# Causal mask of a multi-query attention added by VectorE, per head together with the maximum, in place of a TensorE product into the score bank

## Chip, cores, metric

One core of one Trainium2 chip runs the whole program in one launch. The metric is device microseconds of that core, from runs of the same built program; lower is better.

## What is computed

A decoder of four layers over 16 sequences of 128 tokens, width 128, each layer an attention, a cross attention and a feed-forward part with a normalisation behind each. Only the first part bears on the change: a multi-query attention with 8 heads of width 128, one shared key and one shared value.

```
q = (x @ Wq + bq).reshape(B, T, 8, 128).transpose(0, 2, 1, 3) + pe
k, v = split(x @ Wkv + bkv);  k = k + pe
scores = einsum('bhqd,bkd->bhqk', q, k) / sqrt(128)
scores = where(tril, scores, finfo.min)
attn = einsum('bhqk,bkd->bhqd', softmax(scores), v)
x = layernorm(x + attn.reshape(B, T, 1024) @ Wo)
```

## The kernel before

The program is two loops, `LOOP_A` with eight parts of the decoder and `LOOP_C` with four. All state stays in SBUF. Each part goes over the 16 sequences, called steps, and each step is cut into units. For the multi-query part (kind `mqa`, layer `L0_attn`) a step has two units of four heads; a unit's scores are one PSUM bank of 128 queries by 4 times 128 keys. That makes 32 units.

`Plan` gives each unit a slot in a common time line, and every engine walks the slots in order and issues what is due. The leads for `mqa` are 3 slots for the scores (TensorE), the maximum (VectorE) and the exponential (ScalarE), 2 for the reciprocal (VectorE) and the division by the row sum (GpSimd), 0 for the transposes (`second`, TensorE) and their copy to SBUF (`back`, VectorE), and -1 for the product with the values. So while a unit's scores are made, the unit three places ahead of it in the line is transposed. All engines queue in order; semaphores link them.

The names that the prediction uses, by line:

- L970 and L972, L973: projections of a step, two banks of queries (q0 and q1) and one of key and value. They share banks 6 and 7 in turn with the output product and with the transpose of the state.
- L1101: TensorE's mask product, identity (bf16) times a table of 0 and -1e30, 512 columns, which opens the score bank. L1104: four products of queries and keys that add to it.
- L1126: the four transposes of a unit's probabilities, L1187: the product with the values, L1229: the output product of a step, eight products into one bank, called y below. L1241: the transpose of a finished step's state.
- L1508: VectorE's negated maximum over the whole score bank, four rows of 128 in one instruction. L1329: ScalarE's exponential from the bank, one head at a time, with that negated maximum as bias and the row sum as a second output.
- L1546: VectorE's copy of the transposes. L1539: reciprocal of the row sums. L1419: it adds the position table to q0 or q1 while moving them to SBUF (called a take). L1421 and L1422: the same for key and value. L1591 to L1597: residual sum and statistics of a step, L1602: the normalisation. L1706: GpSimd's division.

Within a pair of slots VectorE's order is: residual and statistics, maximum, copy, reciprocal, key and value, normalisation, and then maximum, copy, reciprocal, take of q0, take of q1. TensorE's y comes behind the projections q0 and q1 and writes the bank that q0 had, so it waits for the take of q0.

Of the kernel before, what the change touches and what calls it, by code (L numbers as in the profile page):

```python
# [11 lines left out]
ALU = mybir.AluOpType  # L12
# [3 lines left out]
B, S, D = 16, 128, 128  # L16
# [7 lines left out]
PB = 8  # L24
# [72 lines left out]


CONTEXT_LEAD = 20
PT_ACT = {"h8": (3,), "h8p": (3,), "h8r": (1, 2, 3)}  # L100


# [23 lines left out]
class Plan:  # L126
# [88 lines left out]
    def closes(self, m):  # L215

        s, i = self.units[m]
        return i == 3 if self.kind(s) in H8 else i % 2 == 1 if self.kind(s) in ("h64c", "h64m") else True

    def later(self, what, s):  # L220

# [404 lines left out]
def decoder_kernel(nc, dram, out, cols):  # L626
    ctx = ExitStack()
    with ctx:
# [6 lines left out]
        def part(tensor, pack, name):  # L635
            a, n = cols[pack][name]
            return tensor[:, a:a + n]
# [17 lines left out]
        sems = {n: sem("body_" + n) for n in body_names}  # L655
# [8 lines left out]
        const = sb("const", [P, sum(n for _, n in cols["const"].values())])  # L664
# [91 lines left out]
        def run_loop(tag, plan, w, scope, last_loop, given, ffn, down=None, space=None, wide_q=None, wide_k=None):  # L756
# [8 lines left out]
            negmax = sb(tag + "negmax", [P, PB, 4], scope=scope)  # L765
            rsum = sb(tag + "rsum", [P, PB, 4], scope=scope)
# [25 lines left out]
            else:  # L792
# [8 lines left out]
                Q8 = ends[:, 0:3072].rearrange("p (a h k) -> p a h k", a=3, h=8)  # L801
# [4 lines left out]
                K8 = sb(tag + "k8", [P, 3, S], scope=scope)  # L806
# [124 lines left out]
            with nc.Block() as block:  # L931
# [15 lines left out]
                def _(pe):  # L947
# [80 lines left out]
                    def scores(n):  # L1028
                        s, i, kind, b = plan.unit(n)
                        if kind in H8 + ("h64c", "h64m") and i % 2:  # L1030
                            return
                        bank = bank_of("scores", n)
# [26 lines left out]
                        if i == 0:  # L1059
# [11 lines left out]
                            if kind == "ffn":  # L1071
# [1 line left out]
                                    weights(pe, s)  # L1073
                                    wait_once(pe, kept["fc_ready"], 3)
                                state_t_ready(pe, s)
                        mask = plan.layer(s).mask
                        if kind == "mqa":
                            wait_once(pe, tables_ready, 1)
                        if kind in H8:
# [21 lines left out]
                            pe.matmul(bank[:, :], ident_b[:, :], causal_b[:, :, :].rearrange("p a k -> p (a k)"), start=True, stop=False)  # L1101
                        if kind == "mqa":
                            for j in range(4):
                                mm = pe.matmul(bank[:, j * S:(j + 1) * S], Q8[:, plan.ring(s, 3), 4 * i + j, :], K8[:, plan.ring(s, 3), :], start=False, stop=j == 3)  # L1104
                        elif kind == "moe":
                            for j in range(4):
                                c = (2 * i + j % 2) * P
                                mm = pe.matmul(bank[:, j * S:(j + 1) * S], W(s, "gate_w" if j < 2 else "up_w")[:, c:c + P], XT[:, b, :], start=True, stop=True)  # L1108
                        elif kind == "ffn":
                            for j in range(2):  # L1110
                                c = (2 * i + j) * P
                                mm = pe.matmul(bank[:, j * S:(j + 1) * S], fc1[:, c:c + P], XT[:, b, :], start=True, stop=True)
# [150 lines left out]
                def _(act):  # L1263
# [48 lines left out]
                    def front(n):  # L1312
                        s, i, kind, b = plan.unit(n)
                        if kind in SOFTMAX:
                            heads, width = (2, 256) if kind == "h64m" else (4, WINDOW) if kind == "h8p" else (4, S)
                            if kind not in STAGES["moved"]:
                                probs_free(act, n)
                            if kind == "h64c":

                                act.wait_ge(sems["moved"], plan.count("moved", n))  # L1320
                                act.activation(Pb[:, n % PB, :], Pb[:, n % PB, :], ACT.Exp).then_inc(sems["exp_done"], 1)
                                return
                            act.wait_ge(sems["negmax_ready"], plan.count("negmax", n))
                            for j in range(heads):
                                p = Pb[:, n % PB, j * width:(j + 1) * width]
                                if kind in STAGES["moved"]:
                                    op = act.activation(p, p, ACT.Exp, bias=negmax[:, n % PB, j:j + 1], accum_out=rsum[:, n % PB, j:j + 1])  # L1327
                                else:
                                    op = act.activation(p, bank_of("scores", n)[:, j * width:(j + 1) * width], ACT.Exp,  # L1329
                                                        bias=negmax[:, n % PB, j:j + 1], accum_out=rsum[:, n % PB, j:j + 1])  # L1330
                            op.then_inc(sems["exp_done"], 1)
                        elif kind == "moe":
                            if i == 0 and b == 0:
                                weights(act, s)
                            act.wait_ge(sems["scores_ready"], plan.count("scores", n))
                            if n >= 3 and plan.unit(n - 3)[2] == "moe":
                                wait_once(act, sems["gate_done"], plan.count("gate", n - 3))
                            for j in range(2):
                                op = act.activation(HS[:, n % 3, j, :], bank_of("scores", n)[:, j * S:(j + 1) * S], ACT.Silu,  # L1339
                                                    bias=W(s, "gate_b")[:, 2 * i + j:2 * i + j + 1])  # L1340
                            op.then_inc(sems["silu_done"], 1)
                        elif kind == "ffn":
                            act.wait_ge(sems["scores_ready"], plan.count("scores", n))
                            hidden_free(act, n)
                            for j in range(2):
                                op = act.activation(H[:, n % PB, j, :], bank_of("scores", n)[:, j * S:(j + 1) * S], ACT.Silu,
                                                    bias=W(s, "fc1_b")[:, 2 * i + j:2 * i + j + 1])
                            op.then_inc(sems["silu_done"], 1)
# [54 lines left out]
                def _(dve):  # L1403
# [84 lines left out]
                    def front(n):  # L1488
                        s, i, kind, b = plan.unit(n)
                        bank = bank_of("scores", n)  # L1490
                        if kind in STAGES["moved"]:
                            probs_free(dve, n)
                        if kind in STAGES["negmax"]:
                            heads = 2 if kind == "h64m" else 4
                            dve.wait_ge(sems["scores_ready"], plan.count("scores", n))
                            of = heads_view(bank[:, :], heads)
                            if kind in STAGES["moved"]:

                                of = heads_view(Pb[:, n % PB, 0:wide(kind)], heads)
                                if kind == "h8p":  # L1500
                                    wait_once(dve, near_in, 32)
                                    add = near[:, :, :].rearrange("p (e u) k -> p u e k", e=4)[:, i, :, :]
                                else:
                                    wait_once(dve, sems["keymask_ready"], attended(s, "h64m") + 1)
                                    add = over(key_mask[:, b % MASK_RING, :, :].rearrange("p a k -> p (a k)"), heads)
                                dve.tensor_tensor(of, heads_view(bank[:, 0:wide(kind)], heads), add, ALU.add).then_inc(sems["moved"], 1)  # L1506
                                dve.wait_ge(sems["moved"], plan.count("moved", n))
                            dve.tensor_reduce(negmax[:, n % PB, 0:heads], of, axis=AX.X, op=ALU.max, negate=True).then_inc(sems["negmax_ready"], 1)  # L1508
                        elif kind == "h64c":
                            wait_once(dve, sems["keymask_ready"], 1)  # L1510
                            dve.wait_ge(sems["scores_ready"], plan.count("scores", n))
                            dve.tensor_scalar(Pb[:, n % PB, :], bank[:, :], -5.0, clip_hi[:, b:b + 1], ALU.max, ALU.min).then_inc(sems["moved"], 1)
                        elif kind == "moe":
                            dve.wait_ge(sems["silu_done"], plan.count("silu", n))
                            hidden_free(dve, n)
                            for j in range(2):
                                op = dve.scalar_tensor_tensor(H[:, n % PB, j, :], bank[:, (2 + j) * S:(3 + j) * S], W(s, "up_b")[:, 2 * i + j:2 * i + j + 1],  # L1517
                                                              HS[:, n % 3, j, :], ALU.add, ALU.mult)
                            op.then_inc(sems["gate_done"], 1)
# [394 lines left out]
```

## Time and profile before

| | |
|---|---|
| runs, us | 1821.96, 1825.95, 1826.14 (median 1825.95) |
| the profiled execution's own time | 1828.74 us, its span 1826.9 us |
| busy share of the span | TensorE 91%, VectorE 78%, ScalarE 66%, GpSimd 40% |
| multi-query stage | first mask product at 13.0 us, last at 144.6 us |
| mean granted TensorE clock | 0.948 |

A span is the time from the first to the last instruction of the profiled execution. A busy share is the time in which an engine had an instruction in work; a matmul's row also holds its way through the array, so the distance from one matmul's start to the next is what it takes from TensorE. The timeline merges neighbouring instructions of one kind (x8, x16); TensorE takes a product of f32 operands in two instructions. In brackets stands what ended an idle time.

### The profile page before, as it was taken

The numbers are of one execution on the slowest core, as the hardware profiler recorded it, in microseconds if no ns is written. First come the engines' busy times: TensorE is split into PE (matmuls) and PEld (weight loads), VectorE is DVE, ScalarE is ACT, GpSimd is POOL, SyncE is SP. The second block draws the span as 40 slices with busy tenths as digits, with TensorE's granted clock in tenths as the row PEclk, the third lists the DMA queues.
The fourth block names the chain that finished last, engine by engine and source line by source line (L and its number), as shares of the span: only waits on it lengthen the run. The fifth ranks groups of instructions, "written<-read, shape, count | busy, mean of one in ns | idle before, by whom it ended". The sixth has DMA issues, their size and how long they took to land. (4 is left out here: it accounts for less than half of the span.)

```text
span 1826.9 us, 41714 instructions
## 1 busy us (share of the span) xinstructions
PE 1658.0 (91%) x14733; PEld 1219.8 (67%) x14795; DVE 1423.5 (78%) x3950; ACT 1212.3 (66%) x4785; POOL 738.6 (40%) x927
## 2 busy tenths in 40 slices
PE   8999999999899998789999997528988999999998
PEld 7886568999655665246678886215556766777667
DVE  5666887777888888988857776878998777777765
ACT  3447996665799994159954443726986676666676
POOL 2235881000466883147710000025765434434446
PEclk9999999999877997799999999759999999999999
DMA  9000000000000000000000001100000000000000
GB/s 297 1 1 2 2 2 2 1 2 2 2 2 2 2 2 1 1 1 2 2 1 2 2 2 52 61 0 1 2 2 1 1 1 1 1 1 1 1 1 25
DMA packets 11678, 22.28 MB, mean 12 GB/s; under 512 B 5200, under 2 KB 8528, under 8 KB 10832
## 3 DMA queue, kind: packets, MB, share of 16 engines
q1 hardware_dynamic: 11472, 19.61, 3.3%
q8 instruction: 120, 1.97, 0.5%
q14 instruction: 86, 0.70, 0.1%
HBM read 18.55 MB, written 1.05 MB: 11 GB/s over the span
## 5 line engine op out<-in xcount | busy, mean ns | idle before, releaser
L1706 POOL TENSOR_TENSOR a_probs<-a_probs,a_rinv 128x512 f32<-128x512 f32 (+1 forms) x288 | 271.8, 945 | 178.5 <-DVE a_rinv L1539 174.8
L1329 ACT ACTIVATE a_probs<-bank,a_negmax 128x128 f32<-128x128 f32 x896 | 324.7, 430 | 18.8 <-DVE a_negmax L1508 18.7
L1706 POOL TENSOR_TENSOR c_probs<-c_probs,c_rinv 128x512 f32<-128x512 f32 x192 | 200.0, 1042 | 208.8 <-DVE c_rinv L1539 205.5
L1742 POOL TENSOR_TENSOR a_rstd<-a_ve,neg_half 128x1 f32<-128x1 f32 x128 | 70.2, 548 | 500.7 <-DVE a_ve L1597 500.5
L1329 ACT ACTIVATION_READ_ACCUMULATOR a_probs<-bank,a_negmax 128x1 f32 x896 | 236.5, 272 | 0.0
L1126 PEld LDWEIGHTS bank<-const,a_probs 128*128 128x128 f32 x1024 | 118.4, 146 | 114.1 <-issue 92.7
L1126 PE MATMUL bank<-const,a_probs 128*128 128x128 f32 x1024 | 178.7, 294 | 0.2
L1508 DVE TENSOR_REDUCE a_negmax<-bank 128x4 f32<-128x512 f32 x224 | 152.0, 680 | 22.2 <-PE bank L1097 18.1
L1546 DVE COPY a_probs_t<-bank 128x512 f32<-128x512 f32 (+1 forms) x192 | 118.6, 617 | 27.8 <-PE bank L1126 27.7
L1108 PE MATMUL bank<-state_t,w_L_ffn 128*128 128x128 f32 x1024 | 136.1, 276 | 0.0
L1327 ACT ACTIVATE c_probs<-c_probs,c_negmax 128x256 f32<-128x256 f32 x256 | 126.9, 502 | 0.0
L1126 PE MATMUL bank<-const,c_probs 128*128 128x128 f32 x768 | 124.3, 285 | 1.7 <-ACT c_probs_t L1356 1.6
L1108 PEld LDWEIGHTS bank<-state_t,w_L_ffn 128*128 128x128 f32 x1024 | 125.3, 193 | 0.2
L1126 PEld LDWEIGHTS bank<-const,c_probs 128*128 128x128 f32 x768 | 83.6, 142 | 51.3 <-issue 27.8
L1356 ACT ACTIVATE c_probs_t<-bank 128x512 f32<-128x512 f32 x176 | 105.3, 599 | 14.6 <-PE bank L1126 14.6
L1097 PE MATMUL bank<-a_kz,a_qk 32*128 32x512 f32 x384 | 111.2, 656 | 0.5 <-ACT a_probs L1329 0.2
L1517 DVE SCALAR_TENSOR_TENSOR a_ends<-bank,w_L_ffn,a_ends 128x128 f32<-128x128 f32 x256 | 77.2, 344 | 37.4 <-ACT a_ends L1339 37.4
L1339 ACT ACTIVATE a_ends<-bank,w_L_ffn 128x128 f32<-128x128 f32 x256 | 76.5, 370 | 36.8 <-PE bank L1108 36.0
L1374 ACT ACTIVATE c_ot<-bank 128x256 f32<-128x256 f32 x64 | 24.5, 384 | 109.7 <-PE bank L1207 109.7
L1329 ACT ACTIVATE c_probs<-bank,c_negmax 128x128 f32<-128x128 f32 x256 | 91.2, 386 | 2.4 <-DVE c_negmax L1508 2.4
L1508 DVE TENSOR_REDUCE c_negmax<-c_probs 128x2 f32<-128x512 f32 x128 | 87.8, 686 | 4.4
L1506 DVE TENSOR_TENSOR c_probs<-bank,c_key_mask 128x512 f32<-128x512 f32 x128 | 87.3, 682 | 0.3
(273 smaller groups left out, 4372.7 us busy)
## 6 DMA issues: line engine op xcount, KB each, us to landing
w_L_ffn<-in_L_ffn SPq DMA_DIRECT2D x1, 3184.0 KB, 20.5
w_L_xattn<-in_L_xattn SPq DMA_DIRECT2D x1, 2050.0 KB, 8.7
w_L_attn<-in_L_attn SPq DMA_DIRECT2D x3, 512.0 KB, 5.7
w_L_xattn<-in_L_xattn SPq DMA_DIRECT2D x1, 1536.0 KB, 8.6
ctx_t<-in_ctxT SPq DMA_DIRECT2D x1, 1024.0 KB, 12.3
ctx<-in_ctx SPq DMA_DIRECT2D x1, 1024.0 KB, 11.9
out<-state SPq DMA_DIRECT2D x16, 64.0 KB, 1.6
state_t<-in_xT SPq DMA_DIRECT2D x1, 768.0 KB, 9.0
```

Of the source, the lines that this page charges most:

```text
L1097: pe.matmul(bank_of("scores", m)[:, :], QK[group, plan.ring(s, 2), 0, :], Kz[group, plan.ring(s, 2), :, :].rearrange("p j k -> p (j k)"), ...
L1108: mm = pe.matmul(bank[:, j * S:(j + 1) * S], W(s, "gate_w" if j < 2 else "up_w")[:, c:c + P], XT[:, b, :], start=True, stop=True)
L1126: mm = pe.transpose(bank[:, j * S:(j + 1) * S], Pb[:, n % PB, j * S:(j + 1) * S], ident)
L1327: op = act.activation(p, p, ACT.Exp, bias=negmax[:, n % PB, j:j + 1], accum_out=rsum[:, n % PB, j:j + 1])
L1329: op = act.activation(p, bank_of("scores", n)[:, j * width:(j + 1) * width], ACT.Exp, bias=negmax[:, n % PB, j:j + 1], accum_out=rsum[:, n ...
L1339: op = act.activation(HS[:, n % 3, j, :], bank_of("scores", n)[:, j * S:(j + 1) * S], ACT.Silu, bias=W(s, "gate_b")[:, 2 * i + j:2 * i + j ...
L1356: act.activation(PT[:, n % PT_RING, 0:wide(kind)], bank_of("second", n)[:, 0:wide(kind)], ACT.Copy).then_inc(sems["pt_act"], 1)
L1506: dve.tensor_tensor(of, heads_view(bank[:, 0:wide(kind)], heads), add, ALU.add).then_inc(sems["moved"], 1)
L1508: dve.tensor_reduce(negmax[:, n % PB, 0:heads], of, axis=AX.X, op=ALU.max, negate=True).then_inc(sems["negmax_ready"], 1)
L1517: op = dve.scalar_tensor_tensor(H[:, n % PB, j, :], bank[:, (2 + j) * S:(3 + j) * S], W(s, "up_b")[:, 2 * i + j:2 * i + j + 1], HS[:, n % ...
L1546: dve.tensor_copy(PT[:, n % PT_RING, 0:wide(kind)], bank_of("second", n)[:, 0:wide(kind)]).then_inc(sems["pt_dve"], 1)
L1706: pool.tensor_tensor(p, p, along(rinv[:, n % PB, 0:heads], wide(kind) // heads), ALU.mult).then_inc(sems["norm_done"], 1)
```

## The change

For the layers in `MASKED_BY_DVE` (only `L0_attn`) TensorE no longer writes the mask into the bank. Each product of L1104 opens and closes its own quarter of the bank. In place of one maximum over the bank VectorE issues, per head, one instruction that adds the head's scores and the f32 mask table, negates the sum, writes it back over the scores in PSUM, and keeps the minimum of it, which is the negated maximum. ScalarE's exponential reads the negated sum with scale -1.

```diff
+MASKED_BY_DVE = ("L0_attn",)
...
+    def masked_by_dve(self, s):
+
+        return self.layer(s).mask == "causal" and self.layer(s).name in MASKED_BY_DVE
...
-                        mask = plan.layer(s).mask
+                        mask = None if plan.masked_by_dve(s) else plan.layer(s).mask
...
-                                mm = pe.matmul(bank[:, j * S:(j + 1) * S], Q8[:, plan.ring(s, 3), 4 * i + j, :], K8[:, plan.ring(s, 3), :], start=False, stop=j == 3)
+                                mm = pe.matmul(bank[:, j * S:(j + 1) * S], Q8[:, plan.ring(s, 3), 4 * i + j, :], K8[:, plan.ring(s, 3), :], start=mask != "causal", stop=mask != "causal" or j == 3)
...
-                                                        bias=negmax[:, n % PB, j:j + 1], accum_out=rsum[:, n % PB, j:j + 1])
+                                                        scale=-1.0 if plan.masked_by_dve(s) else 1.0, bias=negmax[:, n % PB, j:j + 1], accum_out=rsum[:, n % PB, j:j + 1])
...
+                            if plan.masked_by_dve(s):
+                                for j in range(heads):
+                                    op = dve.tensor_tensor_reduce(of[:, j, :], of[:, j, :], part(const, "const", "causal"), scale=-1.0, scalar=3.0e38, op0=ALU.add, op1=ALU.min,
+                                                                  accum_out=negmax[:, n % PB, j:j + 1])
+                                op.then_inc(sems["negmax_ready"], 1)
+                                return
                             dve.tensor_reduce(negmax[:, n % PB, 0:heads], of, axis=AX.X, op=ALU.max, negate=True).then_inc(sems["negmax_ready"], 1)
```

TensorE's queue behind y, before (`a_ends` holds the queries, `a_k` the keys, `body_exp_done` counts the exponentials that free a score bank):

```order
L1229 MATMUL bank<-w_L_attn,a_ot 128x128 x7
L1101 MATMUL bank<-causal_b,ident_b 128x512 [waits body_exp_done]
L1104 MATMUL bank<-a_k,a_ends 128x128 x4
L1187 MATMUL bank<-a_probs_t,a_v 128x512 [waits body_pt_dve]
L1126 MATMUL bank<-const,a_probs 128x128 [waits body_norm_done]
```

and the same place now (lines stand 5 further down):

```order
L1234 MATMUL bank<-w_L_attn,a_ot 128x128 x7
L1109 MATMUL bank<-a_k,a_ends 128x128 [waits body_exp_done]
L1109 MATMUL bank<-a_k,a_ends 128x128 x3
L1192 MATMUL bank<-a_probs_t,a_v 128x512 [waits body_pt_dve]
L1131 MATMUL bank<-const,a_probs 128x128 [waits body_norm_done]
```

The mask product is gone and its wait stands at the first product of the scores; nothing else has moved.

VectorE's queue from the statistics of a step to its next maximum, before:

```order
L1597 TENSOR_SCALAR a_ve<-a_mv 128x1 [waits body_chain_dve]
L1508 TENSOR_REDUCE a_negmax<-bank 128x4 [waits body_scores_ready]
L1546 COPY a_probs_t<-bank 128x512 [waits body_second_ready]
L1539 RECIPROCAL a_rinv<-a_rsum 128x4 [waits body_exp_done]
L1421 SCALAR_TENSOR_TENSOR a_k<-bank,kpe 128x128 [waits body_proj_ready]
L1422 COPY a_v<-bank 128x128
L1602 TENSOR_SCALAR state<-a_r,a_mv,a_rstd 128x128 [waits body_rstd_ready]
```

and now, from the third head of the unit on (ISA is the listing's name for the new instruction and for what comes with it):

```order
L1515 ISA bank,a_negmax<-bank,const 128x128
L1515 ISA a_negmax 128x1
L1515 ISA bank,a_negmax<-bank,const 128x128
L1515 ISA a_negmax 128x1
L1557 COPY a_probs_t<-bank 128x512 [waits body_second_ready]
L1550 RECIPROCAL a_rinv<-a_rsum 128x4 [waits body_exp_done]
L1426 SCALAR_TENSOR_TENSOR a_k<-bank,kpe 128x128 [waits body_proj_ready]
L1427 COPY a_v<-bank 128x128
L1613 TENSOR_SCALAR state<-a_r,a_mv,a_rstd 128x128 [waits body_rstd_ready]
```

One instruction has become eight in the same place: each head is a pass over 128 columns and a read of the accumulator into one column of `a_negmax`. No wait was added between them, and the order of the rest stands.

## Rows read from the trace of the kernel before

**Rows 1.** Busy time by stretch: PE, PEld, DVE, ACT, POOL, then granted clock, DMA, GB/s

```profile
32.00:142.00 110.00, 108.86 (x793) 94.64 (x805) 75.48 (x179) 52.94 (x231) 33.62 (x38) 1.00 0.12 31
280.00:290.00 10.00, 8.56 (x94) 7.67 (x93) 5.33 (x20) 7.39 (x20) 0.55 (x1) 1.00 0.01 2
```

**Rows 2.** Timeline of TensorE over one step: start us, us, instructions

```profile
75.50 2.05 PE L1229 MATMUL bank<-w_L_attn,a_ot 128*128 128x128 f32 x16
77.39 0.38 PE L1101 MATMUL bank<-causal_b,ident_b 128*128 128x512 bf16 x1
77.60 1.05 PE L1104 MATMUL bank<-a_k,a_ends 128*128 128x128 f32 x8
...
79.35 0.60 PE L1126 MATMUL bank<-const,a_probs 128*128 128x128 f32 x4
...
80.24 0.27 PE L1241 MATMUL bank<-const,state 128*128 128x128 f32 x1
80.56 1.05 PE L1104 MATMUL bank<-a_k,a_ends 128*128 128x128 f32 x8
...
82.31 0.60 PE L1126 MATMUL bank<-const,a_probs 128*128 128x128 f32 x4
82.75 1.95 PE L970 MATMUL bank<-state_t,w_L_attn 128*128 128x128 f32 x16
84.59 2.05 PE L1229 MATMUL bank<-w_L_attn,a_ot 128*128 128x128 f32 x16
```

**Rows 3.** Timeline of VectorE over the same step

```profile
77.59 0.29 DVE L1591 TENSOR_TENSOR a_r<-bank,state 128x128 f32<-128x128 f32 x1 [1.25 <-PE bank L1229]
...
78.46 0.15 DVE L1597 TENSOR_SCALAR a_ve<-a_mv 128x1 f32<-128x1 f32 x1
78.69 0.69 DVE L1508 TENSOR_REDUCE a_negmax<-bank 128x4 f32<-128x512 f32 x1
79.99 0.69 DVE L1546 COPY a_probs_t<-bank 128x512 f32<-128x512 f32 x1 [0.61 <-PE bank L1126]
80.60 0.17 DVE L1539 RECIPROCAL a_rinv<-a_rsum 128x4 f32<-128x4 f32 x1
80.68 0.26 DVE L1421 SCALAR_TENSOR_TENSOR a_k<-bank,kpe 128x128 f32<-128x128 f32 x1
80.86 0.28 DVE L1422 COPY a_v<-bank 128x128 f32<-128x128 f32 x1
81.06 0.91 DVE L1602 TENSOR_SCALAR state<-a_r,a_mv,a_rstd 128x128 f32<-128x128 f32 x1
81.89 0.68 DVE L1508 TENSOR_REDUCE a_negmax<-bank 128x4 f32<-128x512 f32 x1
82.95 0.69 DVE L1546 COPY a_probs_t<-bank 128x512 f32<-128x512 f32 x1 [0.39 <-PE bank L1126]
83.56 0.17 DVE L1539 RECIPROCAL a_rinv<-a_rsum 128x4 f32<-128x4 f32 x1
83.85 0.69 DVE L1419 TENSOR_TENSOR a_ends<-bank,qpe 128x512 f32<-128x512 f32 x1
```

**Rows 4.** Waits of TensorE from 32 to 142 us: us in total, times, longest

```profile
PE bank L1229 <- DVE a_ends L1419: 0.5, 2, 0.3
```

**Rows 5.** Timeline of VectorE: the first step's residual sum and the thirteenth's

```profile
32.30 0.29 DVE L1591 TENSOR_TENSOR a_r<-bank,state 128x128 f32<-128x128 f32 x1 [1.32 <-PE bank L1229]
...
142.13 0.29 DVE L1591 TENSOR_TENSOR a_r<-bank,state 128x128 f32<-128x128 f32 x1 [2.14 <-PE bank L1229]
```

**Rows 6.** Line L1101: its weight loads, one per mask product, ns min/median/max, first and last start

```profile
L1101 PEld LDWEIGHTS bank<-causal_b,ident_b x32: 96/99/151, 13.0 to 144.6; 128*128 128x128 bf16 x32
```

**Rows 7.** Timeline of ScalarE: one head's exponential with its accumulator read, and the next

```profile
80.39 0.20 ACT L1329 ACTIVATION_READ_ACCUMULATOR a_probs<-bank,a_negmax 128x1 f32 x1
80.48 0.37 ACT L1329 ACTIVATE a_probs<-bank,a_negmax 128x128 f32<-128x128 f32 x1
80.73 0.21 ACT L1329 ACTIVATION_READ_ACCUMULATOR a_probs<-bank,a_negmax 128x1 f32 x1
80.83 0.37 ACT L1329 ACTIVATE a_probs<-bank,a_negmax 128x128 f32<-128x128 f32 x1
```

## The prediction

> **What bounds the kernel now.** The mask products lie between 13.0 and 144.6 us, 32 of them [rows 6], so only the multi-query stage is at stake, some 7% of the time. I read first the busy time by stretch: from 32 to 142 us TensorE is busy for 108.86 of 110 us at a granted clock of 1.00, VectorE for 75.48, ScalarE for 52.94 and GpSimd for 33.62 [rows 1]. Then the list of TensorE's waits: in those 110 us it waited 0.5 us in all, always y for the take of q0 by VectorE [rows 4]. TensorE sets the pace, and VectorE is the only engine that it ever waits for. That is where the change moves work to, so the third view is the timeline of one step on both engines [rows 2, 3].
>
> In that step y starts at 75.50 and the next y at 84.59: 9.09 us per step [rows 2]. Over twelve steps, from the residual sum at 32.30 to that at 142.13, the mean is 109.83/12 = 9.15 us [rows 5]. I count times from the start of y, 75.50 being zero. TensorE: first transposes 3.85, second transposes 6.81, q0 and q1 from 7.25, next y 9.09. VectorE: residual 2.09, statistics done and first maximum 3.19, copy 4.49, second maximum 6.39, copy 7.45, take of q0 8.35, which ends at 9.04, and y follows 0.05 later [rows 3]. So the two engines already touch: the take of q0 ends just as y is due. Both copies wait, 0.61 and 0.39 us, for the transposes. These waits, with the pause ahead of the take of q0, are the cover for longer maxima.
>
> **What TensorE loses.** From a mask product's start to that of the products behind it is 77.60 - 77.39 = 0.21 us [rows 2]. (The record of the step's second one is missing; the distance from L1241 at 80.24 to L1104 at 80.56 has room for it.) Two per step make 0.42 us; 32 make 6.7 us, and this is the most that the change can give. The table in bf16 is still made for later layers. The wait for the freed bank moves to the first score product, which comes at the same place.
>
> **What VectorE gains.** Per unit one maximum, 0.68 to 0.69 us [rows 3], gives way to four passes of 128 columns and four accumulator reads. No row of before shows either. For the pass the nearest rows are other 128-column instructions that read PSUM: L1421 takes 0.26, L1422 0.28, L1591 0.29 us; I take 0.28. Writing to PSUM has no row, and I give it no price of its own. For the read the nearest row on this engine is L1597, one column, 0.15 us [rows 3].
>
> What matters is the distance from start to start. L1421 starts at 80.68, lasts 0.26, and L1422 starts 0.18 later; the reciprocal lasts 0.17 and is followed 0.08 later [rows 3]. An instruction with no wait in front starts about 0.09 us before the end of the one ahead. A pass then costs 0.19 and a read 0.07, so 0.26 a head. ScalarE has the same construction: exponential at 80.48, its accumulator read 0.25 later, while the exponential lasts 0.37, and the next head 0.10 behind the read [rows 7]; there a read adds 0.10, not 0.07. By that, 0.29 a head. I write T for the time from the first pass to the moment at which the copy can start: 4 x 0.26 = 1.04 by the one, 4 x 0.29 = 1.16 by the other. I take 1.14, nearer to the second, since that one is an accumulator read. The bounds are 1.04, and 4 x (0.28 + 0.15) = 1.72 where nothing overlaps.
>
> The Trainium skill speaks against this change: VectorE: DVE Perf Modes, section "The DRAIN you can't avoid", says that the next VectorE instruction does not start until the pipe of the one before is empty, and its section "Rules for kernel authors" advises fewer instructions rather than fused ones. The trace agrees only in part: L1422 starts 0.08 us before L1421's row ends. By that rule T would be the upper bound, and the outcome the second rival.
>
> **The new step.** With 0.21 us taken out ahead of the first transposes and 0.42 ahead of the second, and a start of the first pass at 3.12 (the statistics' last instruction starts at 78.46 and is over 0.15 later):
> - copy 1 starts at the later of 4.49 - 0.21 = 4.28 and 3.12 + T;
> - the second pass follows 1.90 later, as before (79.99 to 81.89; the normalisation's 0.91 in it is kept, since nothing that I see shortens it);
> - copy 2 at the later of 7.45 - 0.42 = 7.03 and that plus T;
> - the take of q0 at the later of 8.35 - 0.42 = 7.93 and copy 2 + 0.61 + 0.08 (copy to reciprocal, reciprocal to the next);
> - the next y 0.74 behind that, as 83.85 to 84.59.
>
> With T = 1.14: copy 1 at 4.28, second pass 6.18, copy 2 at 7.32, take 8.01, y at 8.75. The step is 0.34 us shorter. T up to 1.06 gives 8.67, the full 0.42; above 1.16 the loop runs through VectorE alone and the step is 3.12 + 1.90 + 0.69 + 0.74 + 2T = 6.45 + 2T. It breaks even at T = 1.32. So 0.08 us a head, which no row of before settles, lies between the whole gain and none.
>
> **What else moves.** ScalarE gets a unit's maximum later by about 0.5 us, but with a lead of three slots; its 52.94 us in 110 leave room [rows 1]. GpSimd's division hangs on the reciprocal, which keeps its place. Before the first y, TensorE runs six mask products that give at most 1.3 us, while VectorE's extra 0.45 us a unit delays the takes; I enter 0.4 us of gain. Behind 142 us the last units overlap with the next part; nothing is entered. The exponential's scale costs nothing, since it is an operand of the same instruction. The clock stays at 1.00: even a TensorE that is busy 8.56 us in 10 kept it [rows 1].
>
> **The sum.** 12 x 0.34 + 0.4 = 4.5 us. The profiled execution took 1828.74 us, 2.8 above the median of the runs shown; it would take 1824.2, and on the median's scale 1825.95 - 4.5 = 1821.5 us.
>
> **The rivals.**
> 1. VectorE is hidden altogether, T at most 1.06. For it: the small instructions of the trace follow each other 0.08 apart. Against it: ScalarE's accumulator read. Then 12 x 0.42 + 1.0 = 6.0 us, and the time is 1820.0. Chance 0.22.
> 2. Slower: the instructions do not overlap, because each read has to wait for its pass and each pass for the read ahead, T = 1.72, or the pass into PSUM is slow to the same effect. The step is 6.45 + 3.44 = 9.89 us, 0.80 longer, with y waiting for the take of q0 in every step; 12 x 0.80 + 1.5 at the start = 11.1 us, 1837.0. It is slower than before by over 0.3% from about T = 1.52 on (12 x 0.40 + 0.7 = 5.5). For it: this is an accumulator that the following instruction must read complete. Against it: ScalarE's read starts 0.12 us before its exponential's row ends. Chance 0.22.
> 3. Only the read waits for its pass, then the next follows closely: 0.28 + 0.07 = 0.35 a head, T = 1.40, a step of 9.25, 12 x 0.16 + 0.4 = 2.3 us lost, 1828.3. TensorE's saving becomes a wait of y. Chance 0.18.
>
> **How the numbers follow.** My forecast, T between 1.06 and 1.32, has 0.38. About 0.3% (5.5 us) is what a measurement of this kernel can tell from no change. Faster by more than that, below 1820.5, needs the first rival, nearly whole, or the edge of the forecast: 0.25. Slower by more, above 1831.4, is the second rival: 0.22. The rest, 0.53, is within. The range goes from the most that TensorE can give, 1825.95 - 6.7 = 1819.2, rounded down to 1819.0, to the second rival's 1837.0, since the cases at either end have about a fifth of the chance each.
>
> **What would show it.** Right: in the stage L1508 gives way to rows of about 0.28 and 0.15 us, eight in 1.1 to 1.2 us from first start to the copy; the distance between residual sums falls to about 8.75 us; y waits for the take of q0 by under 0.2 us, and the copies hardly wait for the transposes. The first rival shows in steps of 8.67 us with copies still waiting. The second shows in passes and reads whose rows do not overlap and in y waiting over a microsecond per step. What would make the prediction wrong is a pass that takes much more than 0.29 us, which PSUM as a destination could bring, or a change of the time outside the first 150 us.

## The result, and the profile after

| | before | changed |
|---|---|---|
| median of 20 runs each, us | 1825.53 | 1820.51 |
| lowest to highest, us | 1820.55 to 1830.56 | 1814.85 to 1827.31 |
| ratio, 95% interval | | 0.9973 [0.9962, 0.9983] |
| the profiled execution's own time, us | 1828.74 | 1820.31 |

The changed kernel is 5.0 us or 0.27% faster; 4.5 us were forecast. That is less than the 0.3% which the prediction names as what a measurement can tell from no change, though the interval lies wholly below 1.

The page's first part, for the changed kernel: busy us, share of the span, instructions.

```profile
PE 1649.9 (91%) x14763; PEld 1210.4 (67%) x14763; DVE 1432.7 (79%) x4174; ACT 1215.3 (67%) x4785; POOL 739.8 (41%) x927
```

VectorE has 224 instructions more than the 3950 of the page before: 32 maxima left, 128 passes and 128 accumulator reads came. Its busy time grew by 9.2 us, and TensorE's fell from 1658.0 by 8.1. Neither number is the gain; that is read from the stage.

Busy time by stretch, changed kernel, columns as in [rows 1]:

```profile
32.00:142.00 110.00, 109.05 (x817) 94.40 (x816) 86.38 (x365) 58.81 (x250) 35.77 (x40) 1.00 0.12 32
```

TensorE is as full as before, VectorE fuller by 11 us. The bound has not moved. The same step as in [rows 2], TensorE's timeline in the changed kernel (lines stand 5 further down: y is L1234):

```profile
71.34 2.05 PE L1234 MATMUL bank<-w_L_attn,a_ot 128*128 128x128 f32 x16
...
73.23 1.06 PE L1109 MATMUL bank<-a_k,a_ends 128*128 128x128 f32 x8
...
74.98 0.60 PE L1131 MATMUL bank<-const,a_probs 128*128 128x128 f32 x4
...
75.98 1.06 PE L1109 MATMUL bank<-a_k,a_ends 128*128 128x128 f32 x8
...
77.73 0.60 PE L1131 MATMUL bank<-const,a_probs 128*128 128x128 f32 x4
78.17 1.95 PE L975 MATMUL bank<-state_t,w_L_attn 128*128 128x128 f32 x16
80.01 2.05 PE L1234 MATMUL bank<-w_L_attn,a_ot 128*128 128x128 f32 x16
```

From y to y it is 80.01 - 71.34 = 8.67 us, where [rows 2] have 9.09. The first transposes come at 3.64 behind y and the second at 6.39 (3.85 and 6.81 before): 0.21 and 0.42 earlier, the two mask products exactly. TensorE pays nothing back.

VectorE's timeline of this step, which answers to [rows 3]:

```profile
74.30 0.15 DVE L1608 TENSOR_SCALAR a_ve<-a_mv 128x1 f32<-128x1 f32 x1
74.37 0.29 DVE L1515 CUSTOM_DVE_ANT_0 bank<-bank,const 128x128 f32<-128x128 f32 x1
74.58 0.14 DVE L1515 DVE_READ_ACCUMULATOR2_ANT a_negmax<- 128x1 f32 x1
74.58 0.33 DVE L1515 CUSTOM_DVE_ANT_0 bank<-bank,const 128x128 f32<-128x128 f32 x1
74.83 0.14 DVE L1515 DVE_READ_ACCUMULATOR2_ANT a_negmax<- 128x1 f32 x1
...
75.33 0.14 DVE L1515 DVE_READ_ACCUMULATOR2_ANT a_negmax<- 128x1 f32 x1
75.62 0.69 DVE L1557 COPY a_probs_t<-bank 128x512 f32<-128x512 f32 x1 [0.15 <-PE bank L1131]
...
77.52 0.29 DVE L1515 CUSTOM_DVE_ANT_0 bank<-bank,const 128x128 f32<-128x128 f32 x1
...
78.48 0.13 DVE L1515 DVE_READ_ACCUMULATOR2_ANT a_negmax<- 128x1 f32 x1
78.48 0.68 DVE L1557 COPY a_probs_t<-bank 128x512 f32<-128x512 f32 x1
...
79.26 0.69 DVE L1424 TENSOR_TENSOR a_ends<-bank,qpe 128x512 f32<-128x512 f32 x1
```

Read the starts. Each accumulator read starts together with the next pass, and the last one together with the copy, where that does not wait. A pass into the bank takes 0.25 us from start to start, the first of four 0.21, and a read has no place of its own in the queue. T, from the first pass to when the copy can start, is 78.48 - 77.52 = 0.96 us. The first copy still waits, 0.15 us.

All passes and reads of the program (line L1515, ns min/median/max):

```profile
L1515 DVE CUSTOM_DVE_ANT_0 bank<-bank,const x128: 285/326/334, 12.8 to 139.8; 128x128 f32<-128x128 f32 x128
L1515 DVE DVE_READ_ACCUMULATOR2_ANT a_negmax<- x128: 131/141/144, 13.0 to 140.0; 128x1 f32 x128
```

Waits from 30 to 142 us, changed kernel, of TensorE (the list answers to [rows 4]) and below of VectorE for the transposes; the second fence has VectorE's for the transposes in the kernel before:

```profile
PE bank L1234 <- DVE a_ends L1424: 0.5, 2, 0.3
PE bank L1234 <- ACT a_ot L1373: 0.4, 1, 0.4
...
DVE a_probs_t L1557 <- PE bank L1131: 1.7, 11, 0.2
```

```profile
DVE a_probs_t L1546 <- PE bank L1126: 11.8, 24, 0.6
```

TensorE does not wait more for VectorE than before. What the longer maxima took is VectorE's own wait for the transposes: 1.7 us remain of 11.8 in the same window.

**How the two profiled executions differ by 8.4 us.** More than the change parts them. The first projections, before's row and then the changed kernel's:

```profile
9.60 3.78 PE L970 MATMUL bank<-state_t,w_L_attn 128*128 128x128 f32 x16 [0.86 <-DVE a_ends L1419]
```

```profile
9.68 2.05 PE L975 MATMUL bank<-state_t,w_L_attn 128*128 128x128 f32 x16 [0.86 <-DVE a_ends L1424]
```

The same 16 matmuls took 3.78 and 2.05 us. It goes by the execution and not by the kernel: the changed kernel profiled a second time (after_again) has 3.78 as well. (The granted clock of 9 to 11.5 us reads 1.00 in all three, so it does not show the cause.) So I compare before with that execution. The first and the thirteenth residual sum of after_again:

```profile
32.43 0.29 DVE L1602 TENSOR_TENSOR a_r<-bank,state 128x128 f32<-128x128 f32 x1 [1.32 <-PE bank L1234]
...
137.14 0.29 DVE L1602 TENSOR_TENSOR a_r<-bank,state 128x128 f32<-128x128 f32 x1 [2.15 <-PE bank L1234]
```

104.71 us for twelve steps against 109.83 [rows 5]: 5.1 us. The first sum is 0.13 later, the one behind the thirteenth is at 144.31 against 149.73, 5.4 us earlier, and the first matmul of the next big part, the experts, at 266.9 against 272.3, again 5.4 (before's line, then that of after_again):

```profile
272.28 1.06 PE L1108 MATMUL bank<-state_t,w_L_ffn 128*128 128x128 f32 x8
```

```profile
266.87 1.06 PE L1113 MATMUL bank<-state_t,w_L_ffn 128*128 128x128 f32 x8
```

The change's gain is complete by 150 us and reaches the experts undiminished.

The start hides a cost. In after_again the first projections begin at 9.88 us and in before at 9.60, since the weights that the program's first matmul waits for came 0.23 us later. From there to the first residual sum it is 22.55 us against 22.70, so 0.15 us is gained, though six mask products have gone; two executions of one kernel differ there by 0.35 (below). TensorE waits there for takes, which stand behind the passes in VectorE's queue; in before no score product waits so (TensorE's timeline of after_again):

```profile
18.46 1.16 PE L1109 MATMUL bank<-a_k,a_ends 128*128 128x128 f32 x8 [0.40 <-DVE a_ends L1424]
...
23.52 1.13 PE L1109 MATMUL bank<-a_k,a_ends 128*128 128x128 f32 x8 [0.35 <-DVE a_ends L1424]
```

The two waits grow with T: they are 0.78 and 1.09 us in e5_two_whole_bank (T = 1.33) and 1.31 and 1.99 in e4_eight_passes (T = 1.80), both below.

### The profile page after: what moved, and what is told of

Same layout as the page of the kernel before. It is cut to its first block and busy times, and to the rows that moved or that the text cites. A ratio compares the mean times of both kernels' runs of the same rounds, so it can differ in the third digit from the quotient of the medians.

```text
span 1818.4 us, 41936 instructions
## 1 busy us (share of the span) xinstructions
PE 1649.9 (91%) x14763; PEld 1210.4 (67%) x14763; DVE 1432.7 (79%) x4174; ACT 1215.3 (67%) x4785; POOL 739.8 (41%) x927
## 5 line engine op out<-in xcount | busy, mean ns | idle before, releaser
L1519 DVE TENSOR_REDUCE a_negmax<-bank 128x4 f32<-128x512 f32 x192 | 130.1, 679 | 18.4 <-PE bank L1102 18.3
```

## The experiments

Three groups of four kernels have the kernel before beside them: e1_both_masks, e2_no_mask, e4_eight_passes and e5_two_whole_bank at 1826.57 us (23 runs); x_all_units, x_two_units, l2_two_units and both_two_units at 1825.89 (28); after_again, no_mask_again, x_two_again and x_first_units at 1828.17 (14). A mean step is a twelfth of the distance from the first residual sum to the thirteenth; before has 9.15 us, the changed kernel 8.73.

### Masks on both engines

```diff
-                        mask = None if plan.masked_by_dve(s) else plan.layer(s).mask
+                        mask = plan.layer(s).mask
```

TensorE's mask product is back beside VectorE's passes, so the mask is added twice.

> The changed kernel with TensorE's mask product put back: the mask is added twice, which changes no result. Theory (TensorE sets the step, VectorE's four passes of T = 0.95 us lie inside its waits): the step is TensorE's old one, 9.09 us, and the time that of the kernel before, 1825.5 us within 2; the copies of the transposes still wait for TensorE. Rival (the passes sit on the path and cost something that the removed product hides): the step is longer than 9.09 us, by up to 2 x (0.95 - 0.61) = 0.7 us, and the time up to 8 us above the kernel before.

1828.94 us, ratio 1.0015 [1.0003, 1.0027]. The steps are 9.09 us and their mean 9.15, as before (two residual sums):

```profile
40.04 0.29 DVE L1602 TENSOR_TENSOR a_r<-bank,state 128x128 f32<-128x128 f32 x1 [1.25 <-PE bank L1234]
49.13 0.29 DVE L1602 TENSOR_TENSOR a_r<-bank,state 128x128 f32<-128x128 f32 x1 [1.25 <-PE bank L1234]
```

In the steps VectorE's added work alone costs nothing, and the gain of the change there is TensorE's. The steps do not explain the 2.4 us above before. The start can hold 0.4 of it: the first residual sum is 21.33 us behind the first projections, which took 2.05; with 3.78 it would be 23.06, against 22.70 before, and two matmuls of TensorE wait 0.41 and 0.27 us there for takes of VectorE. Where the other 2 us lie stays open.

### No mask at all

```diff
-                        mask = plan.layer(s).mask
+                        mask = None if kind == "mqa" else plan.layer(s).mask
```

This is the kernel before without the causal mask of the multi-query attention: TensorE's saving without VectorE's work. (The edit also lets the score products open and close their banks, as in the change.)

> The kernel before without the mask product and with its one maximum per unit; the causal mask of the multi-query part is left out. Theory: VectorE's passes are free in the changed kernel, so this one has the same step, 8.67 us, and the same time, 1820.5 us within 2. Rival (the passes cost part of the gain): this one is faster than the changed kernel, a step under 8.6 us, by 1 us or more over the stage.

> The kernel before without mask product and with one maximum per unit, once more; the causal mask of the multi-query part is left out. What is open: its first median lay 2.7 us below the changed kernel's of another session, while the steps of both were 8.67 us. Theory (VectorE's passes are free, and the difference came from the clock in later parts and between sessions): the same time as the changed kernel beside it, within 2 us. Rival (the passes cost something outside the steps): 2 to 3 us below the changed kernel again.

1817.84 us, 0.9958 [0.9941, 0.9975], and as no_mask_again 1819.46, 0.9949 [0.9934, 0.9963], beside 1820.79, 0.9965 [0.9952, 0.9978], of the changed kernel. The mean step is 8.73 us in all three, a single one 8.67 (two residual sums of no_mask_again):

```profile
84.20 0.29 DVE L1591 TENSOR_TENSOR a_r<-bank,state 128x128 f32<-128x128 f32 x1 [1.25 <-PE bank L1229]
92.87 0.29 DVE L1591 TENSOR_TENSOR a_r<-bank,state 128x128 f32<-128x128 f32 x1 [1.25 <-PE bank L1229]
```

So in the steps the passes cost nothing. At the start they do: from the first projections, which took 3.78 us in all three, to the first residual sum it is 22.20 us in e2_no_mask and 21.85 in no_mask_again, against 22.55 in after_again. That is 0.35 to 0.70 us, once, and about what the two waits of 0.40 and 0.35 us above amount to. The experts begin at 266.8 in no_mask_again and 266.9 in after_again only because the first projections of no_mask_again began 0.65 us later. The medians differ by 1.3 us, with intervals that overlap.

What moves single executions by such amounts is shown by the same stretch in the two profiles of this one kernel, e2_no_mask and then no_mask_again (the attention of the second layer, that the edits don't touch; the number behind the last engine is the granted clock):

```profile
470.00:590.00 120.00, 103.47 (x1186) 62.97 (x1190) 108.92 (x358) 116.17 (x656) 79.50 (x123) 0.86 0.01 2
```

```profile
470.00:590.00 120.00, 109.37 (x1153) 65.96 (x1154) 106.11 (x352) 113.84 (x642) 77.00 (x120) 0.76 0.01 2
```

The clock there was 0.86 once and 0.76 once. Hence single profiles are compared at the stage, and whole kernels by medians.

> The changed kernel once more, beside the next ones on one chip. Theory: steps of 8.67 us; ratio to the kernel before 0.997 within 0.001.

### Eight passes a unit

```diff
+                                probs_free(dve, n)
+                                for j in range(4):
+                                    dve.tensor_tensor_reduce(Pb[:, n % PB, j * S:(j + 1) * S], of[:, j, :], part(const, "const", "causal"), scale=-1.0, scalar=3.0e38, op0=ALU.add, op1=ALU.min,
+                                                             accum_out=extra_max[:, n % 4, j:j + 1])
```

Four passes more per unit, into SBUF instead of the bank; their maxima are not used.

> The changed kernel with four more passes and reads per unit ahead of the four (their results go where the exponential writes later, and are not used). T becomes about 1.9 us. Theory (the loop y, statistics, passes, copy, normalisation, passes, copy, take of q0, y): the step is 6.36 + 2T = 10.2 us, y waits for the take of q0 over a microsecond per step, and the time is 12 x 1.5 + 1 to 3 = 19 to 21 us above the changed kernel, about 1841 us. Rival (VectorE's queue has its slack elsewhere and only its sum counts): VectorE's sum per step is below TensorE's 8.67, the step stays under 9.2 us and the time under 1828.

1842.77 us, 1.0088 [1.0072, 1.0105]. VectorE's timeline of one unit:

```profile
77.98 0.29 DVE L1517 CUSTOM_DVE_ANT_0 a_probs<-bank,const 128x128 f32<-128x128 f32 x1
78.19 0.08 DVE L1517 DVE_READ_ACCUMULATOR2_ANT a_extra_max<- 128x1 f32 x1
78.19 0.29 DVE L1517 CUSTOM_DVE_ANT_0 a_probs<-bank,const 128x128 f32<-128x128 f32 x1
...
78.83 0.30 DVE L1520 CUSTOM_DVE_ANT_0 bank<-bank,const 128x128 f32<-128x128 f32 x1
...
79.04 0.33 DVE L1520 CUSTOM_DVE_ANT_0 bank<-bank,const 128x128 f32<-128x128 f32 x1
79.29 0.14 DVE L1520 DVE_READ_ACCUMULATOR2_ANT a_negmax<- 128x1 f32 x1
...
79.78 0.69 DVE L1562 COPY a_probs_t<-bank 128x512 f32<-128x512 f32 x1
```

T is 79.78 - 77.98 = 1.80 us, and the copy waits for nothing. A pass into SBUF takes 0.21 us from start to start, and so does the first of the four into the bank (78.83 to 79.04); the three behind it take 0.25. TensorE's waits from 30 to 142 us:

```profile
PE bank L1235 <- DVE a_ends L1425: 9.2, 10, 1.0
```

Nine of these waits are 1.00 us each: y waits for the take of q0, as the second rival said. The step is 9.98 us in most places, from one residual sum to the next, where the prediction's 6.45 + 2T gives 10.05. In the changed kernel the first pass starts at 3.03 behind y and not at 3.12, since it begins 0.07 behind the last statistic; with that the loop is 6.36 + 2T = 9.96. Twelve steps cost 120.34 - 109.83 = 10.5 us and the start 4.8 (first residual sum at 37.07 against 32.30).

### Two instructions over the whole bank

```diff
...
-                                for j in range(heads):
-                                    op = dve.tensor_tensor_reduce(of[:, j, :], of[:, j, :], part(const, "const", "causal"), scale=-1.0, scalar=3.0e38, op0=ALU.add, op1=ALU.min,
-                                                                  accum_out=negmax[:, n % PB, j:j + 1])
+                                link(dve.tensor_tensor(of, of, over(part(const, "const", "causal"), heads), ALU.add))
+                                op = dve.tensor_reduce(negmax[:, n % PB, 0:heads], of, axis=AX.X, op=ALU.max, negate=True)
```

`link` puts a wait between the two instructions, and the exponential's scale goes back to 1.

> The mask added by VectorE over the whole bank in one instruction in place, then the old maximum over the bank, with a wait between. Theory: each takes 0.69 us, the second starts after the first has ended, so T is about 0.69 + 0.05 + 0.61 = 1.35 us, and the step 6.36 + 2.7 = 9.06 us: no gain over the kernel before, 1825 us within 2. Rival (what counts is that TensorE does less, not T): step 8.67 us and 1820.5 us.

1825.95 us, 0.9997 [0.9983, 1.0012]. VectorE's timeline of one unit, and TensorE's waits from 30 to 142 us:

```profile
79.94 0.69 DVE L1514 TENSOR_TENSOR bank<-bank,const 128x512 f32<-128x512 f32 x1
80.66 0.69 DVE L1515 TENSOR_REDUCE a_negmax<-bank 128x4 f32<-128x512 f32 x1
81.27 0.68 DVE L1556 COPY a_probs_t<-bank 128x512 f32<-128x512 f32 x1
...
PE bank L1234 <- DVE a_ends L1424: 2.9, 11, 0.7
```

T = 81.27 - 79.94 = 1.33, the step 8.98; 6.36 + 2.66 = 9.02. So a second value of T lies on the line. Twelve steps gain 109.83 - 108.41 = 1.4 us, the first residual sum comes 1.7 later (0.66 of it since the first projections did), and the whole is no change. Two instructions with a wait between them, instead of eight, are the slower form here.

### The same move in the other causal parts

The layers `L0_xattn` and `L2_attn` have four units a step, and TensorE adds their mask with a product into each bank too. (So it does in `L3_attn`, which was not tried.) First all four units of `L0_xattn` are moved, then only two of a step, numbers 1 and 3 or 0 and 2; the same pair is then tried in `L2_attn`:

```diff
-MASKED_BY_DVE = ("L0_attn",)
+MASKED_BY_DVE = {"L0_attn": (0, 1), "L0_xattn": (1, 3)}
...
-        return self.layer(s).mask == "causal" and self.layer(s).name in MASKED_BY_DVE
+        return self.layer(s).mask == "causal" and i in MASKED_BY_DVE.get(self.layer(s).name, ())
...
+                                    if plan.masked_by_dve(s, i + m - n):
+                                        continue
                                     pe.matmul(bank_of("scores", m)[:, :], ident_b[:, :], causal_b[:, :, :].rearrange("p a k -> p (a k)"), start=True, stop=False)
```

All units of `L0_xattn` are moved in x_all_units, (1, 3) for `L0_xattn` in x_two_units and x_two_again, (0, 2) in x_first_units; (1, 3) for `L2_attn` alone beside `L0_attn` in l2_two_units, and for both in both_two_units.

> The changed kernel with the causal mask of the first cross attention (64 units, step 7.50 us in the changed kernel's trace) also added by VectorE. Theory (a part gains where VectorE has room for 0.34 us more per unit): in that stage VectorE is already busy 68.9 of 80 us, 6.5 us per step, and four units add 4 x (0.95 - 0.61) = 1.4; the step becomes 7.5 to 7.9 us, and the time is that of the changed kernel or up to 6 us above. Rival (each removed product of 0.21 us counts, as in the multi-query part): step 6.65 to 7.2 us, 5 to 13 us below the changed kernel.

> The same, but only the second unit of each pair of the first cross attention is masked by VectorE. Theory: TensorE 7.5 - 0.43 = 7.1, ScalarE 76.66/80 x 7.5 = 7.2 and VectorE 6.5 + 0.7 = 7.2 us per step meet; the step is about 7.2 us, 14 steps x 0.3 = 4 us below the changed kernel, some 9 us below the kernel before. Rival (in-order waits between the three eat it): step 7.5 us, the changed kernel's time.

> The changed kernel with the second unit of each pair of the first cross attention masked by VectorE, once more. Theory: its step there is 7.28 us against 7.50, 13 x 0.22 = 2.9 us below the changed kernel beside it, ratio to the kernel before 0.9955. Rival (the first difference was chance): the changed kernel's time within 1 us.

> The same with the first unit of each pair instead of the second. Theory (room counts, not which unit): step 7.28 us and the same time as with the second units. Rival (the place in VectorE's queue counts, as the first unit's maximum stands ahead of the statistics or the takes): step above 7.4 us.

> The changed kernel with the second unit of each pair of the third layer's self attention (step 7.77 us in the changed kernel's trace) also masked by VectorE. Theory: TensorE 7.77 - 0.43 = 7.34, ScalarE 0.966 x 7.77 = 7.5, VectorE 0.85 x 7.77 + 0.7 = 7.3 us; the step is 7.5 us, 14 x 0.26 = 3.6 us below the changed kernel. Rival (ScalarE, which also copies three of four transposes there, sets the step already): 7.77 us and no change.

> Both of these at once. Theory: the gains are in separate stretches and add, about 7.5 us below the changed kernel, 12 to 13 us below the kernel before (ratio 0.993). Rival: as their single runs show none, none here.

| kernel | us | ratio to before | step there, us (changed kernel) |
|---|---|---|---|
| x_all_units | 1823.62 | 0.9987 [0.9977, 0.9997] | 7.66 (7.50) |
| x_two_units | 1817.46 | 0.9958 [0.9944, 0.9973] | 7.28 (7.50) |
| x_two_again | 1818.43 | 0.9951 [0.9937, 0.9965] | 7.27 |
| x_first_units | 1818.82 | 0.9954 [0.9940, 0.9968] | 7.28 |
| l2_two_units | 1825.69 | 0.9998 [0.9985, 1.0011] | 7.92 (7.77) |
| both_two_units | 1818.73 | 0.9966 [0.9953, 0.9979] | 7.27 and 7.92 |

Busy time from 190 to 250 us in the cross attention, first the changed kernel, then x_all_units with TensorE's main wait from 180 to 270 us, then x_two_units with the same:

```profile
190.00:250.00 60.00, 59.53 (x557) 36.14 (x556) 51.66 (x140) 57.76 (x303) 48.64 (x57) 1.00 0.01 2
```

```profile
190.00:250.00 60.00, 52.67 (x515) 34.97 (x515) 58.65 (x353) 55.90 (x288) 46.73 (x55) 0.97 0.01 2
PE bank L1205 <- DVE a_vm L1438: 11.1, 12, 1.1
```

```profile
190.00:250.00 60.00, 57.80 (x559) 35.41 (x551) 58.04 (x264) 59.09 (x311) 50.15 (x59) 1.00 0.01 2
PE bank L1236 <- ACT a_ot L1377: 2.5, 8, 0.4
```

With all units moved, VectorE is busy for 58.65 of 60 us, TensorE waits 11.1 us in 90, some 0.9 a step, for the values that VectorE spreads (`a_vm`), and the step is longer than it was. With two moved, TensorE is down by 1.7 us, VectorE at 58.04, ScalarE at 59.09, and the step is 0.22 us shorter; TensorE's waits are now for ScalarE. (0, 2) gives the same as (1, 3): of a pair it does not matter which unit is moved. In `L2_attn` the same half move makes the step 0.15 us longer. TensorE's timeline there, the transposes of the state in l2_two_units:

```profile
876.11 0.30 PE L1248 MATMUL bank<-const,state 128*128 128x128 f32 x1 [0.39 <-DVE state L1615]
...
884.03 0.30 PE L1248 MATMUL bank<-const,state 128*128 128x128 f32 x1 [0.39 <-DVE state L1615]
```

In each step TensorE waits 0.39 us for VectorE's normalisation, ahead of which one unit's passes now stand in the queue; in the changed kernel this transpose waits for nothing. From the start of the unit's transposes ahead of it to this one it is now 1.04 us (875.07 to 876.11) and was 0.50, which is more than the two mask products, about 0.22 each, gave. I had expected either 7.5 or an unchanged 7.77 there, and neither came. The kernel as a whole lies level with before, so some 5 us above where the changed kernel stands in the other runs (ratio 0.9965 to 0.9973); its 16 steps explain 2.4 of them, and the rest stays open. The two half moves do not add: both_two_units has the 0.22 us a step of the cross attention and loses 0.15 a step in `L2_attn`.

x_two_units is the best version of these: 0.42% below before, and 0.49% as x_two_again. There it stands at 1818.43 us beside 1820.79 of the changed kernel, with intervals that overlap; the gain over the changed kernel rests on the step, 0.22 us shorter in a part of 16 steps, and on the first matmul of the experts, at 263.9 us in x_two_units and 266.9 in after_again, both with 3.78 us for the first projections: 3.0 us.

## Why the prediction was right, and where a term was off

**Right: who sets the pace.** TensorE keeps its 109 of 110 us, and the transposes come 0.21 and 0.42 us earlier. With no mask at all the step is 8.67 too, and with both masks it is 9.09 as before: in the steps the gain is the mask product's time on TensorE and nothing else.

**Right: what covers VectorE.** The copies' waits for the transposes were named as the cover, and they are what was used up: 11.8 us before, 1.7 after. Without any passes, the freed TensorE leaves 9.1 us of them.

**Right: the loop.** From y over statistics, passes, copy, normalisation, passes, copy and take of q0 to the next y: the formula, with 6.36 for 6.45, gives 9.96 and 9.02 us where 9.98 and 8.98 were measured, at T = 1.80 and 1.33. In the changed kernel copy 1 starts 4.28 behind y as forecast, and the second pass at 6.18.

**Mis-sized: T.** The prediction said "nearer to the second, since that one is an accumulator read" and took close to 0.29 us a head, 1.14 in all, with 0.10 for the read from ScalarE's rows [rows 7]. It measured 0.96: the read has no time of its own, and a pass into the bank takes 0.21 us from start to start, or 0.25 behind another one, not 0.19. Both parts were off, in opposite directions. By 1.06 or less the step is bounded by TensorE; so copy 2 is at 7.14 and not 7.32, the take of q0 at 7.92 where TensorE's q0 allows 7.93, and the step 8.67 instead of 8.75. In the stage it is thus the first rival that came, with T at most 1.06 and given 0.22, and not the forecast's own branch. The step has 0.10 us a unit to spare. The first pass, too, came 0.09 earlier than the 3.12 entered, which let the last statistic end first although the prediction's own spacing of instructions gave 3.03.

**Mis-sized: the start.** 0.4 us were entered as a gain there, and 1.0 by the first rival. Measured from the first projections, of equal length, it is 0.15: two score products now wait 0.40 and 0.35 us for takes. And the step behind the thirteenth residual sum, for which nothing was entered, is shorter too, 7.17 us against 7.60. So the stage gave 12 x 0.43 = 5.1 instead of 4.1, the start 0.15 and the step behind 0.43; less the 0.28 by which the first projections of that execution were late, that is the 5.4 between profiles.

**Luck in the number.** The medians differ by 5.0 us, and the interval runs from 3.1 to 6.9, so that it holds the forecast's 4.5 and the first rival's 6.0: the time does not choose between them, the steps do. That 4.5 came so near is owed to terms that were off in opposite directions, the stage too small by 1.0 and the step behind by 0.4, the start too large by 0.25, and to the spread of the medians.

**The rivals that fell.** The second wanted each read to wait for its pass and each pass for the read, T = 1.72; the third only the read, T = 1.40. In the rows shown no read waits for the end of its pass: it starts at 0.21 to 0.25 of 0.29 to 0.33 us, together with the next pass. What the second rival said of the time is true all the same: with T pushed to 1.80, y waits a microsecond and the kernel is 0.9% slower than before.

By the rule of the Trainium skill that the prediction weighed (VectorE: DVE Perf Modes, "The DRAIN you can't avoid"), the next instruction waits for an empty pipe. The trace does not bear it out here: the next pass starts 0.08 us before the row of the one ahead ends. The same section of the Trainium skill adds that a next instruction which is not held starts earlier, and the Trainium skill's section "Two Vector instructions with no wait between them" on the same page says that an instruction which also writes out its accumulator is two, the main one and a read; the trace agrees, with 128 rows of reads beside 128 of passes. The Trainium skill's advice of fewer instructions (the same page, "Rules for kernel authors") fails here on the numbers: two whole-bank instructions, with a wait that the second needs, have T = 1.33, eight small ones 0.96.

## What to carry to other kernels

Work taken off the engine that sets the pace is a gain only up to the receiving engine's waits in that stage: here 0.10 us a unit were left over in the steps while the start already paid, in the cross attention four units were too many and two were a gain, and in `L2_attn` two already made another instruction late. Read the slack step by step, with the loop through both engines written as a formula, and move as many units as fit. Price a queue of small instructions by the distance between starts; a row's length, or the same construction on another engine, misleads.

## What had not been expected of the hardware

- VectorE's accumulator read has no time of its own in the queue: a row of 0.13 to 0.14 us (0.08 behind a pass into SBUF) that starts at the same moment as the next instruction. ScalarE's adds 0.10 [rows 7].
- A pass of 128 columns with the same inputs takes 0.21 us from start to start into SBUF, and also into PSUM where it is the first of four; a pass into PSUM right behind another one takes 0.25. So PSUM as the destination does not cost the 0.04 by itself. Whether the write ahead or the read that belongs to it holds the pass up, no run separates.
- The first 16 projection matmuls took 2.05 us in some executions and 3.78 in others of the same kernel, with a granted clock of 1.00 in the rows of both, and the later stretch from 470 to 590 us was granted 0.76 in one execution and 0.86 in another. Two single profiles can so differ by several microseconds that no edit made; here the equal start, its time taken from the first projections on, and a landmark behind the stage told the change's part from the rest.
